# Lead head of a selective-scan kernel: u moved out by token tile, 1+e through PSUM, other load and issue orders

## The chip, the cores and the metric

One Trainium2 chip, all 8 cores. Each core runs the same program on its own half of a sequence; the cores exchange nothing. The metric is device microseconds of the slowest core from the start of an execution to its end. In this document PE or TensorE, DVE or VectorE, ACT or ScalarE, POOL or GpSimd and SP or SyncE are the engines of a core.

## What is computed

The input x is (4, 1024, 512). Two pre-normalised residual blocks follow each other (here cut to what matters):

```python
def attn(x):                       # x: layer-normed input
    x_dbl = einsum('bld,ed->ble', x, W_xproj)          # 64 + 16 + 16 columns
    dlt, Bm, Cm = split(x_dbl)
    delta = softplus(einsum('blr,dr->bld', dlt, W_dt) + b_dt)
    A = -exp(A_log)                                     # 512 x 16
    # h = exp(delta*A) * h + delta*Bm*u ;  y = sum_n h*C, over 1024 tokens in order
    y = selective_scan(x, delta, A, Bm, Cm)
    return y + x * D_param
def ffn(x):                        # layer-normed again
    h = gelu(bitlinear(x, w_fc))   # rows quantised, weights ternary: sign(round(w / mean|w|)) * mean|w|
    return bitlinear(h, w_proj)
x = x + attn(layernorm(x)); x = x + ffn(layernorm(x))
```

## The kernel before, in words

A core owns 512 tokens. The scan needs the state at the end of the 512 tokens ahead of them, so each core also works out the other half's end state, from tokens handed over in reverse order. That is the *lead* (index 0 in the code), the core's own half is *own* (index 1). Channels lie in 4 tiles of 128 (`a` or `g`), tokens in 4 tiles of 128 (`t`). The program is written by engine, each with its list of instructions in a fixed order and explicit semaphores; an engine that waits holds everything behind the wait.

Four stages follow each other:

1. *Lead head.* SP loads x of the lead (`xl`, one DMA for each token tile), the projection weights `wx`, x of the own half (`xo`, two DMAs), then `wdt`, `b_dt`, `a_log`, `d_param` and the first pieces of the ffn weights (`raw`). VectorE takes the statistics of a tile (L1117, L1123), GpSimd makes the deviations `rs` (L460, L462), VectorE normalises (L1131), TensorE transposes all token tiles into banks by channel (L943), ScalarE moves each channel tile out as `ut` (L606), TensorE projects (`make_dc`, L846), ScalarE moves the result out as `dc` (L617), TensorE makes z for each channel tile (L866). Softplus of z is taken as max(z,0) + ln(1+exp(-|z|)) with a correction: with e = exp(-|z|), r = (1+e)-1 and e-r make up for what 1+e loses by rounding. ScalarE takes |z| and e (L626, L630) and later the logarithm (L638), VectorE takes r (`one_plus`, L1137), the correction is on VectorE for two tiles and on GpSimd for two (L1142, L467), VectorE adds max(z,0) (`positive`, L1150) and the logarithm (L1157) and takes prefix sums of delta (`delta_sums`, L1168). GpSimd multiplies by u (L478), TensorE transposes that (L876), ScalarE moves it out (`evac_dut`, L644). While TensorE waits it runs transposes of the identity matrix (`keep_warm`, L295). Own x is normalised on VectorE in between.
2. *Lead steps.* 64 steps (16 states times 4 channel tiles). ScalarE takes a decay exp(A * prefix sum) for each (L653, L661), VectorE multiplies it by an input term and sums into one column of `hst` (L1251, L1248). For 48 steps TensorE fills a PSUM bank with the input term (L902, three banks in turn); for the 16 *direct* steps (`POOL_STEPS`) GpSimd makes it in SBUF (L500), and ScalarE's decay goes into a single PSUM bank `da_direct`, which is free only when VectorE's direct step before has ended. Between the steps, at step numbers of a hand-made table `AT`, stand pieces of work for the own half (u, projection, softplus, delta*u) and for the ffn weights: sums of magnitudes (L602, L1173), rounding, signs. ScalarE may run 8 decays ahead of VectorE.
3. *Own scans*, 64 prefix scans on VectorE (L1277) with GpSimd products (L544) and TensorE transposes.
4. *The ffn.*

## Time and profile before

| | us |
|---|---|
| median of 3 runs (255.62 to 255.92) | 255.91 |
| the profiled execution's own time | 255.99 |
| its span, first to last instruction, slowest core (core 3) | 254.2 |
| spans of all cores | 252.8 to 254.2 |
| busy share of the span: PE, DVE, ACT, POOL | 90%, 85%, 77%, 67% |
| stages on core 3: first lead step on VectorE, first own scan | 35.55, 95.94 |

Times in rows of the trace are microseconds from the first instruction. A row of the timeline gives start, duration, engine, line, operation, output <- inputs, shapes, how many in a row were merged (x4), and in brackets the engine's idle time before it with the one that ended it. PEld are TensorE's weight loads. PEclk is the clock granted to TensorE as a share of 2.4 GHz. A busy share is an average over the whole run; stages have different limits, so a change to one stage is read in that stage.

### The profile page before, as it was taken

What the parts mean: (1) busy time and instruction counts of PE and PEld (TensorE: products, weight loads), DVE (VectorE), ACT (ScalarE), POOL (GpSimd) and SP (SyncE); (2) the same over time, 40 slices, a digit from 0 to 9 for tenths busy, and PEclk for the clock granted to TensorE, in tenths of its full rate; (3) what the DMA queues carried; (4) which work ended last, traced back from release to release, by engine and by line L of the source; (5) the groups of instructions that cost most, each with busy time, mean ns of one, the idle gap of its engine ahead of it and who ended that gap; (6) DMA issues with size and microseconds to landing.
All of it is one profiled execution on the core that took longest, in us unless ns stands there. A gap on an engine that the chain in (4) does not pass through costs nothing. (4 is left out here: it accounts for less than half of the span.)

```text
span 254.2 us, 4597 instructions; the slowest of 8 cores (252.8 to 254.2 us)
## 1 busy us (share of the span) xinstructions
PE 228.4 (90%) x1600; PEld 178.9 (70%) x1600; DVE 215.9 (85%) x361; ACT 195.6 (77%) x315; POOL 169.7 (67%) x190
## 2 busy tenths in 40 slices
PE   5689879999779986999999989988999988999995
PEld 5538778888669975889897977866754435555574
DVE  2679987878999798999999999999998899879431
ACT  2149699899998999999978969979338899875210
POOL 3332989998699806898999998987368881041000
PEclk9999999999999998899999999999999999999999
DMA  6899500001910469910000000000000000001111
GB/s 158 255 308 315 180 3 3 6 0 39 248 48 3 165 166 295 309 59 0 3 3 0 3 0 3 0 0 1 4 0 0 3 0 1 0 3 41 41 42 43
DMA packets 4672, 17.47 MB, mean 69 GB/s; under 512 B 1237, under 2 KB 1493, under 8 KB 2986
## 3 DMA queue, kind: packets, MB, share of 16 engines
q1 hardware_dynamic: 4650, 17.18, 22.8%
q8 instruction: 13, 0.21, 0.3%
q14 instruction: 9, 0.07, 0.1%
HBM read 16.09 MB, written 1.09 MB: 68 GB/s over the span
## 5 line engine op out<-in xcount | busy, mean ns | idle before, releaser
L544 POOL TENSOR_TENSOR pp<-hh,cb 128x512 f32<-128x512 f32 (+1 forms) x62 | 73.4, 1215 | 19.5 <-DVE hh L1277 18.4
L653 ACT ACTIVATE w<-delta,neg_a 128x512 f32<-128x512 f32 x64 | 45.1, 717 | 6.3 <-DVE hh L1277 6.3
L932 PE MATMUL y<-ident,pp 128*128 128x128 f32 x256 | 42.6, 285 | 6.7 <-POOL pp L544 3.8
L1277 DVE TENSOR_TENSOR_SCAN hh<-w,hst,aux 128x512 f32<-128x512 f32 (+1 forms) x40 | 42.8, 1100 | 1.4 <-PE aux L902 0.8
L932 PEld LDWEIGHTS y<-ident,pp 128*128 128x128 f32 x256 | 28.9, 144 | 15.7 <-POOL pp L544 11.3
L1277 DVE TENSOR_TENSOR_SCAN hh<-w,hst,dbu 128x512 f32<-128x512 f32 (+1 forms) x32 | 37.0, 1194 | 1.3 <-PE dbu L910 0.8
L902 PE MATMUL dbu<-bs,dut 128*128 128x128 f32 x256 | 32.1, 277 | 2.3 <-DVE w L1251 2.2
L673 ACT ACTIVATE bs<-dut,bt 128x512 f32<-128x512 f32 x48 | 34.0, 715 | 0.0
L902 PEld LDWEIGHTS dbu<-bs,dut 128*128 128x128 f32 x256 | 30.5, 192 | 4.9 <-issue 3.8
L653 ACT ACTIVATE w<-dsum,neg_a 128x512 f32<-128x512 f32 x48 | 31.7, 710 | 0.0
L1017 PE MATMUL y<-w,delta 128*128 128x512 f16 x128 | 29.4, 379 | 1.5 <-DVE delta L1338 1.5
L1065 PE MATMUL aux<-w,cb 128*128 128x512 f16 (+1 forms) x128 | 26.8, 352 | 0.0
L1251 DVE SCALAR_TENSOR_TENSOR w<-w,dbu 128x512 f32<-128x512 f32 x32 | 21.5, 685 | 5.0 <-PE dbu L902 4.1
L1017 PEld LDWEIGHTS y<-w,delta 128*128 128x128 f16 x128 | 12.3, 98 | 15.1 <-DVE delta L1338 2.4
L500 POOL TENSOR_TENSOR pp<-work_lead,hh 128x512 f32<-128x512 f32 x16 | 21.2, 1339 | 0.0
L902 PE MATMUL aux<-bs,dut 128*128 128x128 f32 x128 | 17.2, 277 | 2.2 <-DVE w L1251 2.1
L1065 PEld LDWEIGHTS aux<-w,cb 128*128 128x128 f16 x128 | 12.5, 98 | 9.0
L902 PEld LDWEIGHTS aux<-bs,dut 128*128 128x128 f32 x128 | 15.7, 192 | 3.6 <-issue 3.6
L910 PE MATMUL aux<-ident,bs 128*128 128x128 f32 x104 | 16.6, 274 | 0.6 <-DVE hh L1277 0.6
L793 ACT ACTIVATE cb<-y 128x512 f16<-128x512 f32 x12 | 7.0, 592 | 10.9 <-PE y L1048 10.9
L910 PE MATMUL dbu<-ident,bs 128*128 128x128 f32 x88 | 14.4, 287 | 1.0 <-ACT bs L673 1.0
L486 POOL TENSOR_TENSOR bs<-ident,bt 128x512 f32<-128x512 f32 x12 | 12.5, 1044 | 3.2 <-ACT bt L621 3.2
(184 smaller groups left out, 462.7 us busy)
## 6 DMA issues: line engine op xcount, KB each, us to landing
cb<-in_w_pieces SPq DMA_DIRECT2D x4, 1024.0 KB, 9.2
cb<-c_dram SPq DMA_DIRECT2D x4, 1024.0 KB, 6.5
xl<-in_x_lead SPq DMA_DIRECT2D x4, 256.0 KB, 4.4
xo<-in_x_own SPq DMA_DIRECT2D x2, 512.0 KB, 9.5
hh<-b_dram SPq DMA_DIRECT2D x1, 1024.0 KB, 7.8
work_lead<-in_w_pieces SPq DMA_DIRECT2D x1, 1024.0 KB, 8.1
dsum<-in_w_pieces SPq DMA_DIRECT2D x1, 1024.0 KB, 10.5
xl<-in_w_pieces SPq DMA_DIRECT2D x1, 1024.0 KB, 13.4
```

The lines of the kernel that those rows point to most:

```text
L486: nc.gpsimd.tensor_tensor(lead_dg[:, j] if c == LEAD else dg[:, j % 2], ident[:, :].unsqueeze(1).to_broadcast([P, NT, P]), bt[:, c, :, n:n ...
L500: nc.gpsimd.tensor_tensor(pp[:, k % 4], work[LEAD][:, a * CH:(a + 1) * CH], b_wide[:, n - DIRECT[0]], ALU.mult).then_inc(direct_done, 1)
L544: nc.gpsimd.tensor_tensor(pp[:, r % 4, lo:hi], hh[:, r % 4, lo:hi], cb[:, n // per, n % per * CH + lo:n % per * CH + hi], ALU.mult).then_i ...
L653: nc.scalar.activation(da[:, g % DA], source, ACT.Exp, scale=neg_a[:, a, n:n + 1]).then_inc(exp_ready, 1)
L673: nc.scalar.activation(bs[:, m % BS, t * D:(t + 1) * D], dut[:, OWN, t], ACT.Copy, scale=bt[:, OWN, t, n:n + 1]).then_inc(bs_ready, 1)
L902: i = nc.tensor.matmul(fill[bank_of(f)][:, t * P:(t + 1) * P], dut[:, c, t, a * P:(a + 1) * P], lead_dg[:, j, t] if c == LEAD else dg[:, j ...
L910: i = nc.tensor.transpose(fill[bank_of(f)][:, t * P:(t + 1) * P], bs[:, m % BS, t * D + a * P:t * D + (a + 1) * P], ident[:, :])
L932: i = nc.tensor.matmul(y[:, t, a * P:(a + 1) * P], pp[:, r % 4, t * P:(t + 1) * P], ident[:, :], is_transpose=True, start=(s == 0), stop=( ...
L1017: m = nc.tensor.matmul(zb[:, k], part[:, i, a * P:(a + 1) * P], w1[:, a, k * 512:(k + 1) * 512], start=(v == 0 and a == 0), stop=(v == 1 a ...
L1065: m = nc.tensor.matmul(acc[:, cols], part[:, i % 2, q * P:(q + 1) * P], w2[:, q, cols], start=(k == 0 and v == 0 and a == 0), stop=(k == H ...
L1251: nc.vector.scalar_tensor_tensor(da[:, i % DA], da[:, i % DA], 1.0, fill[bank_of(k)], ALU.mult, ALU.mult, accum_out=hst[:, s:s + 1]).then_ ...
L1277: nc.vector.tensor_tensor_scan(hh[:, r % 4, lo:hi], da[:, (STEPS + s) % DA, lo:hi], fill[bank_of(fill_of_own[r])][:, lo:hi], hst[:, s:s + ...
```

## The change

What it does:

- The lead's u is transposed and moved out by token tile instead of channel tile; the projection is done in two halves of 256 tokens; the normalisation of tiles 2 and 3 no longer waits for both statistics. The deviations of the lead are made by ScalarE (logarithm, then exponential with -0.5).
- For the lead's correction ScalarE writes 1+e into a PSUM bank (`plus_one`), and VectorE makes (that - 1) - e in one operation (`excess`), subtracted later; `one_plus` and the correction of the lead go, on VectorE and GpSimd.
- The sum of magnitudes of the first weight piece is made by VectorE in two halves, at steps 1 and 9, instead of ahead of the softplus; ScalarE's three sums are all placed in the steps.
- `wdt` and `b_dt` are loaded ahead of own x. A_log and D_param have semaphores of their own; the exponential of A moves in front of the move of `dc`, the skip diagonal on GpSimd from the head to step 51.
- Warm-up transposes 30 to 24 (plus 8 and 4 between the token tiles), the keep-warm run 68 to 28.
- The lead's instructions are interleaved anew on all engines, and the table `AT`, `POOL_STEPS` and `DIAG_AT` have new numbers.

```diff
-    STAT_PARTS = [(LEAD, 0, NT // 2), (LEAD, NT // 2, NT), (OWN, 0, NT)]
+    STAT_PARTS = [(LEAD, 0, 2), (LEAD, 2, 3), (LEAD, 3, 4), (OWN, 0, NT)]
+    PART_OF = [0, 0, 1, 2]
-    WARM_UP, WARM_DELTA, WARM_FFN = 30, 68, 26
+    WARM_UP, WARM_DELTA, WARM_FFN = 24, 28, 26
+    WARM_TILES = [0, 8, 4]
-    POOL_STEPS = [4, 6, 8, 10, 11, 13, 16, 19, 22, 26, 35, 38, 44, 48, 50, 57]
+    POOL_STEPS = [5, 6, 7, 9, 11, 13, 15, 19, 22, 26, 34, 37, 40, 42, 54, 62]
     AT = dict(
-        pe_ut0=7, pe_ut1=8, pe_ut2=8, pe_ut3=8, pe_dc0=9, pe_dc1=10, pe_dc2=10, pe_dc3=13, pe_bt=17, pe_z0=19,
-        pe_z1=20, pe_z2=25, pe_z3=27, pe_gamma=12, pe_dut0=53, pe_dut1=55, dve_r0=27, dve_z0=33, dve_r1=30, dve_z1=35,
-        dve_gamma=12, act_lead_dut0=0, act_lead_dut1=0, act_lead_dut2=2, act_lead_dut3=2, act_ut0=8, act_ut1=9,
-        act_dc=14, act_bt=18, act_z0=24, act_e0=27, act_z1=31, act_e1=31, act_ln=35, act_dut0=61, act_dut1=61, abs3=1,
-        round0=27, round1=28, round2=46, round3=63, sign0=29, sign1=30, sign2=49, sign3=56, corr0=32, corr1=34, du0=48,
-        du1=52, ln0=38, ln1=46,
+        pe_ut0=4, pe_ut1=5, pe_ut2=5, pe_ut3=7, pe_dc0=9, pe_dc1=10, pe_dc2=13, pe_dc3=14, pe_bt=18, pe_z0=22,
+        pe_z1=22, pe_z2=22, pe_z3=26, pe_gamma=16, pe_dut0=52, pe_dut1=55, dve_r0=23, dve_z0=32, dve_r1=30, dve_z1=42,
+        dve_gamma=15, abs0=9, abs0b=1, abs1=1, abs2=6, skip_dg=51, act_lead_dut0=0, act_lead_dut1=1, act_lead_dut2=2,
+        act_lead_dut3=2, act_ut0=7, act_ut1=10, act_dc=18, act_bt=20, act_z0=26, act_e0=26, act_z1=28, act_e1=31,
+        act_ln=37, act_dut0=57, act_dut1=62, abs3=1, round0=28, round1=39, round2=42, round3=52, sign0=37, sign1=30,
+        sign2=55, sign3=53, corr0=41, corr1=42, du0=43, du1=58, ln0=37, ln1=48,
     )
-    DIAG_AT = [None, None, 8, 11, 11, 17, 21, 21, 24, 33, 39, 54]
+    DIAG_AT = [None, None, 4, 4, 9, 17, 22, 27, 27, 41, 43, 56]
...
+        plus_bank = [y[:, 3], y[:, 0], y[:, 3], y[:, 3]]
...
(SP)
-                for p in range(PAIRS):
-                    sp.dma_start(xo[:, 2 * p:2 * p + 2], x_own_t[:, 2 * p:2 * p + 2]).then_inc(xo_in[p], 16)
                 sp.wait_ge(id_ready, 4)
                 sp.dma_start(wdt[0:R, :], wdt_t).then_inc(w_in, 16)
                 sp.dma_start(wdt[ONE:ONE + 1, :], b_dt).then_inc(w_in, 16)
-                sp.dma_start(neg_a[:, :, :], a_log).then_inc(w_in, 16)
-                sp.dma_start(dpar[:, :], d_param).then_inc(w_in, 16)
+                for p in range(PAIRS):
+                    sp.dma_start(xo[:, 2 * p:2 * p + 2], x_own_t[:, 2 * p:2 * p + 2]).then_inc(xo_in[p], 16)
+                sp.dma_start(neg_a[:, :, :], a_log).then_inc(a_in, 16)
+                sp.dma_start(dpar[:, :], d_param).then_inc(d_in, 16)
...
(GpSimd)
-                for k in range(len(STAT_PARTS)):
-                    rstd(k)
+                rstd(len(STAT_PARTS) - 1)
                 pool.wait_ge(id_ready, 5)
-                skip_diagonal()
                 diagonal(LEAD, 0, LEAD_DIAG[0])
-                for g in (2, 3):
-                    correction(LEAD, g)
-                for g in (0, 1):
-                    du(LEAD, g)
+                du(LEAD, 0)
+                du(LEAD, 1)
                 diagonal(LEAD, 1, LEAD_DIAG[1])
                 for g in (2, 3):
                     du(LEAD, g)
                 for i, ((n, a), pool_turn, k) in enumerate(lead_steps):
+                    if i == AT["skip_dg"]:
+                        skip_diagonal()
...
(ScalarE)
+                def rstd(k):
+                    c, lo, hi = STAT_PARTS[k]
+                    act.wait_ge(mv_ready, k + 1)
+                    nc.scalar.activation(rs[:, c, lo:hi], mv[:, c, lo:hi, 1], ACT.Ln, bias=ln_eps[:, 0:1]).then_inc(ve_ready, 1)
+                    act.wait_ge(ve_ready, k + 1)
+                    nc.scalar.activation(rs[:, c, lo:hi], rs[:, c, lo:hi], ACT.Exp, scale=-0.5).then_inc(rs_ready, 1)
+                def evac_lead_ut(t):
+                    act.wait_ge(ut_full, t + 1)
+                    nc.scalar.activation(ut[:, LEAD, :, t * P:(t + 1) * P], y[:, t].rearrange("p (a t) -> p a t", a=ND),
+                                         ACT.Copy).then_inc(ut_ready, 1)
+                def plus_one(g):
+                    act.wait_ge(e_ready, g + 1)
+                    if g == 0:
+                        act.wait_ge(ut_ready, NT)
+                    if g >= 2:
+                        act.wait_ge(corr_ready, g - 1 if g == 2 else g)
+                    nc.scalar.activation(plus_bank[g], work[LEAD][:, g * CH:(g + 1) * CH], ACT.Identity, bias=1.0).then_inc(plus_ready, 1)
...
                 nc.scalar.preload_act_table_set("natural_log_exp_and_others")
-                for g in range(ND):
-                    evac_ut(LEAD, g)
+                act.wait_ge(const_ready, 6)
+                rstd(0)
+                evac_lead_ut(0)
+                evac_lead_ut(1)
+                rstd(1)
+                rstd(2)
+                evac_lead_ut(2)
+                evac_lead_ut(3)
+                act.wait_ge(a_in, 16)
+                nc.scalar.activation(neg_a[:, :, :], neg_a[:, :, :], ACT.Exp).then_inc(a_ready, 1)
                 evac_dc(LEAD)
-                for g in range(2):
-                    abs_z(LEAD, g)
-                    exp_z(LEAD, g)
+                abs_z(LEAD, 0)
+                exp_z(LEAD, 0)
+                plus_one(0)
+                abs_z(LEAD, 1)
+                exp_z(LEAD, 1)
                 evac_bt(LEAD)
-                for g in range(2, ND):
-                    abs_z(LEAD, g)
-                    exp_z(LEAD, g)
-                act.wait_ge(w_in, 4 * 16)
-                nc.scalar.activation(neg_a[:, :, :], neg_a[:, :, :], ACT.Exp).then_inc(a_ready, 1)
-                for g in range(ND):
-                    log_z(LEAD, g)
-                magnitudes(ABS_BY_ACT[0])
-                magnitudes(ABS_BY_ACT[1])
+                plus_one(1)
+                log_z(LEAD, 0)
+                abs_z(LEAD, 2)
+                exp_z(LEAD, 2)
+                log_z(LEAD, 1)
+                plus_one(2)
+                abs_z(LEAD, 3)
+                exp_z(LEAD, 3)
+                log_z(LEAD, 2)
+                plus_one(3)
+                log_z(LEAD, 3)
+                evac_dut(LEAD, 0)
...
(TensorE)
+                def lead_dc(h):
+                    pe.wait_ge(wx_in, 16)
+                    pe.wait_ge(ut_ready, 2 * h + 2)
+                    half = slice(h * HALF_CH, (h + 1) * HALF_CH)
+                    for a in range(ND):
+                        i = nc.tensor.matmul(fill[3][0:ONE, half], wx[:, a], ut[:, LEAD, a, half],
+                                             start=(a == 0), stop=(a == ND - 1))
...
                 for t in range(NT):
                     pe.wait_ge(u_ready, t + 1)
                     for a in range(ND):
-                        i = nc.tensor.transpose(y[:, a, t * P:(t + 1) * P], work[LEAD][:, t * D + a * P:t * D + (a + 1) * P], ident[:, :])
-                        if t == NT - 1:
-                            i.then_inc(ut_full, 1)
-                for a in range(ND):
-                    make_dc(LEAD, a)
+                        i = nc.tensor.transpose(y[:, t, a * P:(a + 1) * P], work[LEAD][:, t * D + a * P:t * D + (a + 1) * P], ident[:, :])
+                    i.then_inc(ut_full, 1)
+                    if t < NT - 1:
+                        keep_warm(fill[0], WARM_TILES[t])
+                    if t == 2:
+                        lead_dc(0)
+                lead_dc(1)
...
-                keep_warm(y[:, ND - 1], WARM_DELTA)
+                pe.wait_ge(bt_ready, 1)
+                keep_warm(y[:, 1], WARM_DELTA)
...
(VectorE)
+                def excess(g):
+                    dve.wait_ge(plus_ready, g + 1)
+                    nc.vector.scalar_tensor_tensor(corr[LEAD][:, span(LEAD, g)], plus_bank[g], -1.0, work[LEAD][:, span(LEAD, g)],
+                                                   ALU.add, ALU.subtract).then_inc(corr_ready, 1)
...
-                for t in range(NT):
+                stats(LEAD, 0)
+                stats(LEAD, 1)
+                aggregate(0)
+                normalise(LEAD, 0)
+                normalise(LEAD, 1)
+                for t in (2, 3):
                     stats(LEAD, t)
-                    if t % 2 == 1:
-                        aggregate(t // 2)
-                for t in range(NT):
+                    aggregate(t - 1)
                     normalise(LEAD, t)
...
-                magnitudes(ABS_BY_DVE[0])
...
-                one_plus(LEAD, 0)
...
+                excess(0)
                 positive(LEAD, 0)
+                excess(1)
+                add_ln(LEAD, 0)
+                delta_sums(0)
                 positive(LEAD, 1)
...
+                add_ln(LEAD, 1)
+                excess(2)
+                delta_sums(1)
+                positive(LEAD, 2)
+                add_ln(LEAD, 2)
+                excess(3)
+                positive(LEAD, 3)
+                add_ln(LEAD, 3)
+                delta_sums(2)
+                delta_sums(3)
```

## Rows read from the trace of the kernel before

**Rows 1.** The cores: span and mean granted TensorE clock of each.

```profile
core 0: 253.3 us, clock 1.000
core 3: 254.2 us, clock 0.992
```

**Rows 2.** Timeline of VectorE, first own scan, core 0 and then core 3.

```profile
96.03 1.28 DVE L1277 TENSOR_TENSOR_SCAN hh<-w,hst,dbu 128x512 f32<-128x512 f32 x1 [0.29 <-PE dbu L910]
...
95.94 2.45 DVE L1277 TENSOR_TENSOR_SCAN hh<-w,hst,dbu 128x512 f32<-128x512 f32 x2 [0.32 <-PE dbu L910]
```

**Rows 3.** Stretches, core 0 then 3: length, busy (x instructions) by engine, PEclk, DMA, GB/s.

```profile
100.00:103.30 3.30, 2.57 (x20) 2.15 (x20) 3.23 (x3) 3.30 (x7) 3.30 (x3) 1.00 1.04 310
...
100.00:103.30 3.30, 3.25 (x15) 3.25 (x16) 2.35 (x3) 3.30 (x6) 3.30 (x3) 0.50 0.99 298
```

**Rows 4.** Stretch from the move of dc to the first own scan, columns as before.

```profile
16.44:95.94 79.50, 71.59 (x549) 63.45 (x550) 70.25 (x167) 72.47 (x109) 61.21 (x44) 1.00 0.36 106
```

**Rows 5.** Waits of ScalarE from 16 to 96: in total, times, longest.

```profile
ACT aux L661 <- DVE pp L1248: 2.8, 5, 0.9
ACT dut L644 <- PE y L876: 2.6, 3, 1.5
```

**Rows 6.** Timeline of the head, up to the projection's move out.

```profile
5.61 0.25 DVE L1123 BATCH_NORM_AGGREGATE mv<-st 128x2 f32<-128x6 f32 x2
...
12.76 3.64 PE L846 MATMUL aux<-ut,wx 128*96 128x512 f32 x8 [0.45 <-ACT ut L606]
...
16.44 0.59 ACT L617 ACTIVATE dc<-aux 96x512 f32<-96x512 f32 x1 [2.36 <-PE aux L846]
16.65 1.04 POOL L454 TENSOR_TENSOR skip_dg<-ident,dpar 128x512 f32<-128x512 f32 x1
```

**Rows 7.** ScalarE: durations of a 128x1 copy (min/median/max ns); the four moves of u.

```profile
L758 ACT ACTIVATE hst<-hh x8: 185/186/203, 170.9 to 176.1; 128x1 f32<-128x1 f32 x8
...
12.02 2.07 ACT L606 ACTIVATE ut<-y 128x512 f32<-128x512 f32 x4 [10.02 <-PE y L943]
```

**Rows 8.** Timeline of TensorE: warm-up and keep-warm transposes.

```profile
2.58 5.98 PE L295 MATMUL dbu<-ident 128*128 128x128 f32 x30 [2.58 <-POOL ident L442]
...
22.02 7.59 PE L295 MATMUL y<-ident 128*128 128x128 f32 x68
```

**Rows 9.** ScalarE: first |z| and e, six decays in a row, durations of a magnitude sum.

```profile
18.31 0.60 ACT L626 ACTIVATE delta<-dbu 128x512 f32<-128x512 f32 x1 [1.28 <-PE dbu L866]
18.95 0.63 ACT L630 ACTIVATE work_lead<-delta 128x512 f32<-128x512 f32 x1
...
82.76 3.77 ACT L653 ACTIVATE w<-dsum,neg_a 128x512 f32<-128x512 f32 x6
...
L602 ACT ACTIVATE w<-cb x3: 1893/1894/1898, 25.3 to 33.0; 128x2048 f16<-128x2048 f32 x3
```

**Rows 10.** VectorE in the head: timeline, and the durations of the additions of the logarithm.

```profile
19.26 2.27 DVE L1173 TENSOR_REDUCE wsum<-cb 128x1 f32<-128x2048 f32 x1
...
23.70 0.68 DVE L1150 SCALAR_TENSOR_TENSOR delta<-dbu,delta 128x512 f32<-128x512 f32 x1
...
28.67 2.33 DVE L1168 TENSOR_TENSOR_SCAN dsum<-y,delta 128x512 f32<-128x512 f32 x2
...
35.55 0.66 DVE L1251 SCALAR_TENSOR_TENSOR w<-w,dbu 128x512 f32<-128x512 f32 x1
...
L1157 DVE TENSOR_TENSOR delta<-delta,pp x4: 677/680/1768, 26.4 to 32.7; 128x512 f32<-128x512 f32 x4
```

**Rows 11.** Own x: its second pair's statistics, the issue of wdt, a stretch's DMA rate.

```profile
13.62 1.29 DVE L1117 BATCH_NORM_STATS2 st<-xo 128x6 f32<-128x512 f32 x2 [0.24 <-DMA xo<-in_x_own]
...
4.09 1.98 SPq L397 DMA_DIRECT2D wdt<-in_wdt_t  x1
...
5.00:13.60 8.60, 6.62 (x38) 5.40 (x38) 5.64 (x13) 1.58 (x4) 2.20 (x4) 1.00 0.90 259
```

**Rows 12.** Timeline of TensorE: two fills of a bank in a row.

```profile
37.19 2.02 PE L902 MATMUL dbu<-bs,dut 128*128 128x128 f32 x16
```

More of the change, by code:

```diff
@@ L697, in _ @@
                     for g in range(ND):
-                        if i == AT[f"act_lead_dut{g}"]:
+                        if g > 0 and i == AT[f"act_lead_dut{g}"]:
                             evac_dut(LEAD, g)
@@ L703, in _ @@
                         evac_bt(OWN)
-                    for j in ABS_BY_ACT[2:]:
+                    for j in ABS_BY_ACT:
                         if i == AT[f"abs{j}"]:
@@ L1230, in _ @@
                         if i == AT[f"dve_r{p}"]:
-                            one_plus(OWN, p)
-                        if "corr" in OWN_BY_DVE and i == AT[f"corr{p}"]:
-                            correction(OWN, p)
+                            one_plus(p)
                         if i == AT[f"dve_z{p}"]:
```

79 lines of the change are left out of this document (35 added, 44 removed).

## The prediction, made before the changed kernel was run

> **What bounds the kernel now.** I read the cores first: the slowest is core 3 with 254.2 us, core 0 takes 253.3 [rows 1]. The first scan of the own half starts at 96.03 us on core 0 and at 95.94 on core 3 [rows 2], so what follows takes 157.3 and 158.3. The 0.9 between them is TensorE's clock: from 100 to 103.3 core 3 is granted 0.50 (the 1.2 GHz level) where core 0 is granted 1.00 (2.4 GHz) [rows 3]. Nothing behind the first scan is edited except indices, so the question is when that scan starts, and every microsecond there is one at the end.
>
> The busy row of the stretch from the lead's projection (its move out of PSUM starts at 16.44) to the first scan (95.94) is next: ScalarE is busy 72.47 of 79.50, TensorE 71.59, VectorE 70.25 [rows 4]. None of them is alone at the limit; ScalarE is fullest, with 7.03 idle. Its waits say where: 2.8 at direct steps (five, for VectorE's step before), 2.6 for the transposes of delta*u [rows 5], and 1.3 for the first z [rows 9]. I therefore keep a ledger of ScalarE: the start of the scan moves by what is added to its busy time, less what goes out of its idle time, if the two other full engines keep up.
>
> **Part 1, up to the projection.** Before, the statistics of the first two lead tiles are ready at 5.86; the deviations follow on GpSimd, VectorE takes all four statistics before it normalises, the projection runs from 12.76 for 3.64, and the move starts at 16.44 [rows 6]. After, ScalarE takes two small operations instead: 0.19 each by a 128x1 copy [rows 7], with hand-offs about 0.5 (bounds 0.4 and 0.8), so tiles 0 and 1 are normalised by 7.4. TensorE is not free then: 30 warm-up transposes last 5.98 from 2.58 [rows 8], 24 last 4.8 to 5.1, to 7.4 to 7.7. Tile 0 is transposed at 7.7, and moved by 9.0, tile 1 by 9.5 (four moves of 512 columns take 2.07, so 0.49 from one to the next [rows 7]). ScalarE issues in order, and the second deviation stands behind both moves: 9.8 instead of about 8.7. Tile 2 is normalised by 10.4, then tile 3's statistics, a third deviation (11.7) and its normalisation (12.3) follow. On TensorE tile 2's transposes, 4 warm-ups and the first half of the projection end at 13.05 (half of eight passes of 0.43 is 1.72), and tile 3 stands behind that: transposed 13.7, moved 14.4, second half 14.5 to 16.4. **The move of dc starts at 16.45, against 16.44: the earlier start of the head is given back in order of issue.** If a half costs more than 1.72, at most the full 3.64, this is up to 1.9 later; I take 1.72 because the columns streamed are halved. The exponential of A now stands in front of dc and waits for its load. No row shows that landing; GpSimd's skip diagonal, which waits for the same group, starts at 16.65 [rows 6], so dc loses 0 to 0.45; I take 0, since the same bytes lie ahead of it.
>
> **Part 2, delta of the lead.** The old r = (1+e)-1 took VectorE or GpSimd two operations; now ScalarE writes 1+e into PSUM and VectorE does one. Four operations of 128x512 on ScalarE: an absolute value takes 0.60 and the exponential after it 0.63 [rows 9], decays of the same size follow each other at 0.61 ((3.77-0.72)/5 [rows 9]). I take 0.62, together **+2.5** (bounds 2.1 and 2.9). VectorE's operation reads PSUM and SBUF, as the 0.68 one does [rows 10]. Placed in the new order: |z0| 18.3, e0 19.0, 1+e0 19.65 to 20.3; log3 ends at 27.9, the first move of delta*u follows at once. VectorE: four such operations, four of max (0.61 from one to the next), four additions (0.60), four prefix sums (two take 2.33 [rows 10], 1.13 each) and two short waits from 20.35 on end at 33.1, against 35.55 for its first step before [rows 10]. So VectorE gains 2.4, but the magnitude sum of 2.27 [rows 10] that filled a hole in the head now stands in the steps in two halves: net nothing. The additions can meet GpSimd's work: one took 1.77, its median is 0.68 [rows 10], so 0 to 1.1 each; I take 0, GpSimd's product starts only after each addition.
>
> Two covers are thin here. 1+e of group 3 shares a PSUM bank with group 2, so it waits for VectorE's operation on group 2, which I have ending at 26.65 for a ScalarE free at 26.7: any delay of VectorE goes straight into ScalarE. And VectorE stands behind the own half's normalisation, whose x is now issued behind the projection weights. Before, the second pair's statistics start at 13.62 [rows 11]; 0.13 MB more ahead of it is 0.5 at the rate of this stretch [rows 11], the normalisation ends about 19.3 (without the diagonal beside it), 1.05 ahead of need. If each of the two weight loads holds SP for the 1.98 that the first one takes now [rows 11], x is 4 late and ScalarE loses up to 2.9. I take 0: the long issue looks like a full queue, and in the new place the queue holds 1 MB less, the two loads of x.
>
> **Part 3, the 64 lead steps.** ScalarE's other sums (1.89 each [rows 9]) all stand in the steps now, two at step 1, one at step 6. They move inside the ledger and add nothing to its busy time, but they hold the decays behind them. From 28.45: decay 0, the second move, two sums to 33.2, decay 1, the last two moves to 35.0, decay 2. TensorE's third fill needs these moves: it starts at 34.6. A fill is 0.89 (two take 2.02 with the tail [rows 12]), and from there TensorE is full to about 60, but for 1.1 in front of the own projection, which waits for ScalarE's move at step 7. Idle time that stays: 1.3 for the first z; 0.1 for 1+e; four direct steps (9 to 15) at 0.1 to 0.3, together 0.7, because the sum at step 6 and the two own moves now lie between direct steps; 0.7 at step 28, where |z| of the own pair waits for TensorE's last z, placed behind fill 25; 0.6 at steps 40 and 42. **Sum 3.4 of 7.03.**
>
> The other engines: GpSimd reaches the own correction (step 41) near 60, VectorE needs it at 66. VectorE waits 2.9 at step 23 for the own e of step 26, and from step 43 on is fed by TensorE, eighteen fills of 0.89 with three banks ahead; I have its last step end at 94.3. ScalarE ends its first own decay at 94.6, so neither sets a later time. The skip diagonal goes from the head to step 51 on GpSimd, which has room there.
>
> **Sum.** Busy 72.47 + 2.5 - 0.2 (the exponential of A moved ahead) = 74.75; idle 3.4; together 78.2 against 79.5: **the first scan starts 1.3 earlier**, near 94.6. Against the profiled execution's own 255.99 that is **254.7**. The median of the runs is 255.91, 0.08 below; I don't shift for it. About 0.5 us (0.2%) is what a measurement of this kernel can tell from no change.
>
> **Rivals.** *TensorE's clock falls in the hand-over.* The keep-warm run, 68 transposes over 7.59 from 22.02 to 29.6 [rows 8], is cut to 28 and ends near 25.2. From there to 34.6 TensorE has only four groups of transposes and two fills, some 3.5 us of work in 9.4. The trace has one fall: behind the gaps in TensorE's work at the change to the own scans core 3 had 0.50 for 3.3 us, and core 0, with the same gaps, kept 1.00 [rows 3]. The Trainium skill, page "TensorE: Matmul & The Clock Gate", section "HAM oscillation — how this bites in real kernels", says that groups of matmuls with long enough waits between them are each begun at the half rate; by that rule the change would pay this toll where it cut the keep-warm. Here it would fall on the fills of steps 2 to 4: up to 3.3 us at half pace, 1.6 lost on TensorE, of which the wait of 1.1 at the own projection gives part back; ScalarE then waits at its second direct step. That is 0.6 to 1.6, middle 1.2, and one core suffices, as the slowest counts: **255.9**, no change. Against it: the cores that pay here need not be those that pay at 100, so part of it hides behind the 0.9 that core 3 pays today.
>
> *ScalarE's waits are moved, not removed.* A direct step needs ScalarE's decay in a single PSUM bank, and that needs VectorE's direct step before it; VectorE in turn has more in the steps (the two half sums). If ScalarE keeps 5.3 or more of its idle time there, the 2.3 added decide: with all 7.03 the stretch is 81.8, 2.3 longer, 258.3; with 6 it is **257.0**, slower. For it speaks that the waits at direct steps are the largest row today [rows 5], and that each of my placements assumes no further delay; against it, that 2.6 at the first moves plainly goes, since ScalarE is later there than TensorE.
>
> *More goes than I count.* If the waits at steps 28 to 42 vanish too, and no core falls to 0.50 around 100, it is 253.3 or so.
>
> **How the numbers follow.** Forecast as worked (253.9 to 255.3) 0.46; more gained, 0.08; the clock, 0.22; an even outcome by small delays of VectorE or of the own x, 0.05; ScalarE's waits moved, 0.19. So faster 0.54, same 0.27, slower 0.19. The range leaves out the far ends of the gain and of the slower case: 253.4 to 257.2.
>
> **What would show it.** In the profile after: the move of dc at 16.2 to 16.7 (much earlier: the order of issue costs less than I say; later: the load of A or the half projection); 1+e at 0.6 each and the fourth not waiting; VectorE's first step near 33; ScalarE's idle time up to the first scan near 3.4; the first scan near 94.6. A granted clock under 1 between 31 and 38 makes the first rival, an idle time over 5 the second. I am wrong if the scan starts at or after 95.9 on most cores, or if a stretch behind it changes its length by more than the 0.9 of the clock.

## The result, and the profile after

The changed kernel takes 257.88 us (median of four runs, 257.53 to 257.96) against 255.83 beside it: a ratio of 1.0079, 95% interval 1.0061 to 1.0096. It is **0.8% slower**, where I forecast 254.7. The profiled execution took 257.53, its slowest span is 255.7 (core 4) and its shortest 252.7 (core 6). The cores of before lay 1.4 apart, those of after lie 3.0 apart, so the first question is what the slow ones have that core 6 has not.

The cores after (beside [rows 1]):

```profile
core 0: 255.2 us, clock 0.987
core 4: 255.7 us, clock 0.979
core 6: 252.7 us, clock 1.000
```

VectorE's first own scan after, core 0, core 4, core 6 (beside [rows 2]):

```profile
97.69 2.45 DVE L1334 TENSOR_TENSOR_SCAN hh<-w,hst,dbu 128x512 f32<-128x512 f32 x2
...
97.84 1.28 DVE L1334 TENSOR_TENSOR_SCAN hh<-w,hst,dbu 128x512 f32<-128x512 f32 x1
...
95.42 2.45 DVE L1334 TENSOR_TENSOR_SCAN hh<-w,hst,dbu 128x512 f32<-128x512 f32 x2
```

Behind the scan core 6 needs 157.3, as core 0 did before, and core 4 157.9. So the time is lost ahead of the scan, and in two ways. On core 4 it is TensorE's clock in the hand-over, the stretch from about 24 to 42 in which TensorE transposes delta*u and makes the first fills. Stretches of core 4 and then core 6 (columns as in [rows 3]):

```profile
34.00:38.00 4.00, 3.35 (x16) 3.38 (x17) 1.71 (x5) 4.00 (x8) 4.00 (x4) 0.50 0.00 0
38.00:42.00 4.00, 4.00 (x29) 4.00 (x29) 2.00 (x6) 1.82 (x3) 2.14 (x3) 0.73 0.00 0
100.00:104.00 4.00, 3.11 (x16) 2.83 (x16) 3.91 (x4) 4.00 (x8) 4.00 (x5) 0.70 1.04 305
...
34.00:38.00 4.00, 3.50 (x31) 3.53 (x32) 2.98 (x8) 4.00 (x7) 4.00 (x4) 1.00 0.00 0
```

In 34 to 38 core 4 runs 16 matmuls where core 6 runs 31, and in 38 to 42 its ScalarE has only 1.82 of work. The third fill and its neighbours on TensorE, core 4 and then core 6, ahead of them core 6's keep-warm (beside [rows 8] and [rows 12]):

```profile
21.36 3.22 PE L301 MATMUL y<-ident 128*128 128x128 f32 x28
...
31.84 0.66 PE L925 MATMUL y<-ident,work_lead 128*128 128x128 f32 x4 [1.44 <-POOL work_lead L483]
34.65 2.04 PE L951 MATMUL aux<-bs,dut 128*128 128x128 f32 x8 [2.15 <-POOL bs L491]
36.48 3.62 PE L951 MATMUL dbu<-bs,dut 128*128 128x128 f32 x16
...
34.50 1.13 PE L951 MATMUL aux<-bs,dut 128*128 128x128 f32 x8 [1.91 <-POOL bs L491]
35.47 1.95 PE L951 MATMUL dbu<-bs,dut 128*128 128x128 f32 x16
```

The gaps ahead of the third fill differ little (2.15 and 1.91), but core 4 comes out of its gap at half pace. On cores 1, 2, 3, 5 and 7 this gap is shorter, 1.1 to 1.5, and they too need 1.66 to 2.05 for the eight matmuls that core 6 does in 1.13: the length of this one gap does not decide. Seven of the eight cores show a clock under 1.00 between 30 and 42, and four (0, 3, 4 and 7) again between 96 and 106. What a fall in the hand-over costs goes with how long it lasts. On cores 1, 2, 3 and 5, back at 0.98 or more in 38 to 42, the scan lies 80.2 to 80.3 behind the move of dc; on cores 7 and 4, at 0.81 and 0.73 there, 81.5 and 82.15; on core 6 79.64.

On core 0 it is something else. Its dc is the latest of the eight (16.81), and its scan lies 80.88 behind that, 1.2 more than core 6's. VectorE's r = (1+e)-1 of the own first pair, and GpSimd beside it, core 0 and then core 6:

```profile
57.09 3.41 DVE L1189 TENSOR_SCALAR dut<-xl 128x1024 f32<-128x1024 f32 x1 [3.05 <-ACT xl L645]
...
56.76 1.97 POOL L311 TENSOR_SCALAR cb<-cb,inv_gam 128x2048 f32<-128x2048 f32 x1
58.69 1.26 POOL L505 TENSOR_TENSOR pp<-work_lead,hh 128x512 f32<-128x512 f32 x1
...
56.86 1.38 DVE L1189 TENSOR_SCALAR dut<-xl 128x1024 f32<-128x1024 f32 x1 [3.05 <-ACT xl L645]
...
55.69 2.00 POOL L311 TENSOR_SCALAR cb<-cb,inv_gam 128x2048 f32<-128x2048 f32 x1
57.63 1.74 POOL L505 TENSOR_TENSOR pp<-work_lead,hh 128x512 f32<-128x512 f32 x1
```

The same instruction takes 3.41 or 1.38. On core 0 it starts 0.3 into GpSimd's rounding, and ends 0.55 after the product behind that rounding; on core 6 it starts 1.2 into the rounding and ends 0.55 after it, and the product is the one that is longer (1.74 against 1.26). The second r, which found GpSimd standing still, took 0.69 on every core; before the change the first took 0.80 to 0.84.

The stretch from dc to the scan on core 6, whose clock does not fall, and ScalarE's waits in it (beside [rows 4] and [rows 5]):

```profile
15.78:95.42 79.64, 67.78 (x510) 59.08 (x510) 68.58 (x165) 74.87 (x113) 56.51 (x42) 1.00 0.35 115
...
ACT aux L686 <- DVE pp L1305: 1.4, 2, 1.0
ACT delta L641 <- PE dbu L912: 1.3, 1, 1.3
ACT w L605 <- DMA cb<-in_w_pieces: 0.7, 1, 0.7
ACT dut L641 <- PE y L912: 0.4, 1, 0.4
ACT y L655 <- DVE delta L1195: 0.3, 1, 0.3
```

79.64 against 79.50 in [rows 4]: even on the core that loses least, the changed path from dc on is no shorter. The head's small operations and 1+e on ScalarE, core 6 (beside [rows 6] and [rows 9]):

```profile
8.60 0.30 ACT L614 ACTIVATE rs<-mv,ln_eps 128x1 f32<-128x1 f32 x1
8.93 0.20 ACT L616 ACTIVATE rs<-rs 128x1 f32<-128x1 f32 x1
...
15.78 0.59 ACT L632 ACTIVATE dc<-aux 96x512 f32<-96x512 f32 x1 [1.95 <-PE aux L885]
18.94 0.60 ACT L655 ACTIVATE y<-work_lead 128x512 f32<-128x512 f32 x1
```

VectorE where [rows 10] had it, core 6:

```profile
32.71 0.66 DVE L1308 SCALAR_TENSOR_TENSOR w<-w,dbu 128x512 f32<-128x512 f32 x1
...
33.29 1.21 DVE L1228 TENSOR_REDUCE wsum<-cb 128x1 f32<-128x1024 f32 x1
```

Its first lead step starts at 32.71 (35.02 to 35.73 before), its second own r at 64.49 (64.27 to 65.00 before): 2.3 or more gained by step 0 and all of it given back by step 30, where the two half sums (2.4), and a wait of 3.05 for the own e, now stand.

### The profile page after: what moved, and what is told of

The parts are those of the page before. It is cut to its first block and busy times, and to the rows that moved or that the text cites. A ratio compares the mean times of both kernels' runs of the same rounds, so it can differ in the third digit from the quotient of the medians.

```text
span 255.7 us, 4552 instructions; the slowest of 8 cores (252.7 to 255.7 us)
## 1 busy us (share of the span) xinstructions
PE 226.9 (89%) x1574; PEld 178.2 (70%) x1574; DVE 214.4 (84%) x360; ACT 199.5 (78%) x325; POOL 162.4 (64%) x184
## 5 line engine op out<-in xcount | busy, mean ns | idle before, releaser
L951 PE MATMUL dbu<-bs,dut 128*128 128x128 f32 x256 | 34.1, 286 | 0.9 <-DVE w L1308 0.6
L951 PEld LDWEIGHTS dbu<-bs,dut 128*128 128x128 f32 x256 | 32.2, 201 | 3.1 <-issue 2.4
L951 PE MATMUL aux<-bs,dut 128*128 128x128 f32 x128 | 18.2, 287 | 6.4 <-DVE w L1308 4.2
L951 PEld LDWEIGHTS aux<-bs,dut 128*128 128x128 f32 x128 | 16.5, 200 | 8.9 <-issue 6.5
## 6 DMA issues: line engine op xcount, KB each, us to landing
xl<-in_x_lead SPq DMA_DIRECT2D x4, 256.0 KB, 4.0
```

The source lines that it names most:

```text
L951: i = nc.tensor.matmul(fill[bank_of(f)][:, t * P:(t + 1) * P], dut[:, c, t, a * P:(a + 1) * P], lead_dg[:, j, t] if c == LEAD else dg[:, j ...
```

## The experiments

Two theories at first. C: the clock in the hand-over made a gain into a loss. S: the new order itself is longer. All runs stand beside runs of the kernel before on the same chip (255.83 to 256.0 us). "Keep-warm" is a run of transposes whose result nobody reads.

**Keep-warm back into the hand-over.**

```diff
                 lead_dut(0)
+                keep_warm(y[:, 1], 14)
                 lead_dut(1)
...
                         lead_dut(2)
+                        pe.wait_ge(dut_ready, 2)
+                        keep_warm(y[:, 1], 12)
                         lead_dut(3)
+                        pe.wait_ge(z_ready, 3)
+                        keep_warm(fill[2], 16)
```

> The kernel after, with keep-warm transposes put back into the three gaps of the hand-over (14 between the transposes of delta*u of group 0 and 1, 12 between those of group 2 and 3, 16 ahead of the third fill); all else as after. Theory C (TensorE's clock fell in the hand-over, and that alone turned the gain into a loss): the granted clock stays 1.00 between 30 and 42 on all cores, the first own scan starts at 95.2 to 95.8 on every core as it did on core 6 after (95.42), where after had up to 97.84; cores that fall near 100 still pay 0.9, so the time is 255.0 to 255.6, against 257.9 after. Rival S (the new order itself is longer, by waits of ScalarE and VectorE, and the clock only goes with it): the first scan stays near 96.5 to 97.8 and the time is 257.5 to 258.2.

Measured: 258.39 (ratio 1.0108, 1.0079 to 1.0138), above the ranges of both theories. The clock did stay at 1.00 from 24 to 60 on all cores, and three cores (2, 4 and 7) came to 253.2 to 253.5 as C says. But on the other five r took 2.88 to 3.27 and their spans are 255.6 to 256.5. C is right about the clock and wrong that it is all. With the clock whole, most cores come to r earlier and so earlier in GpSimd's rounding:

```profile
56.05 3.27 DVE L1194 TENSOR_SCALAR dut<-xl 128x1024 f32<-128x1024 f32 x1 [3.05 <-ACT xl L645]
```

That is core 6, which had r at 1.38 in the change. In the traces of the change, of this run and of the next, r takes 1.35 to 1.38 where it starts at most 0.83 before the end of the rounding, and 2.66 to 3.41 where it starts 0.89 or more before it: one core of the change, five here, six in the next. So curing the one disturbance brings more cores into the other.

**The same, and keep-warm at the start of the own scans.**

```diff
                         pe.wait_ge(dut_ready, ND + PAIRS)
+                        keep_warm(y[:, 0], 14)
                     pe.wait_ge(*prod_of[r])
```

> As the run with the warm gaps, and 14 more keep-warm transposes ahead of the first gather of the own scans, where TensorE waits 1.7 for GpSimd's first product. Theory C: no clock under 1.00 near 100 either, so the slowest core loses its 0.9 there: every core like core 6 after (span 252.7), time 254.3 to 254.8. Rival S: no better than the run with the warm gaps alone, and if the transposes delay the first gather, 0.2 to 0.5 slower than it.

Measured: 257.87 (1.0076, 1.0060 to 1.0093), no gain on the change. The fall near 100 is gone on all cores; six cores have r at 2.66 to 3.30, cores 3 and 5 at 1.36 and 1.35 (spans 253.1 and 252.8). On core 2 r is followed by a gap on TensorE and by a fall of the clock in the next stretch; r of core 2, its gap, its clock, and r of core 5:

```profile
56.77 3.26 DVE L1195 TENSOR_SCALAR dut<-xl 128x1024 f32<-128x1024 f32 x1 [3.05 <-ACT xl L645]
...
60.78 1.13 PE L951 MATMUL aux<-bs,dut 128*128 128x128 f32 x8 [2.42 <-DVE w L1314]
...
62.00:66.00 4.00, 4.00 (x24) 4.00 (x23) 2.44 (x9) 4.00 (x8) 1.48 (x2) 0.58 0.02 4
...
56.98 1.35 DVE L1195 TENSOR_SCALAR dut<-xl 128x1024 f32<-128x1024 f32 x1 [3.05 <-ACT xl L645]
```

So r costs twice: 1.9 of VectorE, and on cores 1, 2 and 4 another fall of the clock behind it. The prices can be read between the cores of this run: the scan lies 79.6 to 79.8 behind dc with the short r (cores 3 and 5), 80.9 with the long r and no fall (0, 6 and 7), 82.4 to 82.5 with both (1, 2 and 4). Cores 0 and 6 have the same gap on TensorE (2.34 and 2.45) without the fall.

**The kernel before with the short keep-warm alone, and with the own-scan keep-warm alone.**

```diff
-    WARM_UP, WARM_DELTA, WARM_FFN = 30, 68, 26
+    WARM_UP, WARM_DELTA, WARM_FFN = 30, 28, 26
```

> The kernel before with one part of the change alone: the keep-warm run ahead of the first transposes of delta*u cut from 68 to 28. Theory C: TensorE idles from about 25 to 30 and the granted clock falls to 0.5 somewhere between 31 and 40 on some cores or most; the fills there take 1.95 for one instead of 1.0 and the slowest core gets 0.8 to 2 longer: 256.6 to 257.8. Rival S: the transposes computed nothing and stand beside work of VectorE, so nothing changes: 255.6 to 256.1.

> The kernel before with only the 14 keep-warm transposes ahead of the first gather of the own scans. Theory C: the fall to 0.50 at 100 to 103 that cores 2, 3 and 7 had is gone, and with it the 0.9 by which their stretch behind the first scan is longer: 254.8 to 255.3. Rival S: that difference between cores has another cause and stays, 255.6 to 256.1.

Measured: 256.62 (1.0023, 1.0011 to 1.0034) and 255.32 (0.9976, 0.9966 to 0.9986). In the profiled execution of the first (257.49, the longest of twelve) the clock fell on every core between 24 and 38, yet seven of them stayed at 252.3 to 254.2; only core 6, the one still at 0.63 from 34 to 38, came to 255.6. The own-scan keep-warm took the fall at 100 from all cores (spans 252.9 to 253.5). Core 6 of the first run, core 3 of the second:

```profile
30.00:34.00 4.00, 3.38 (x15) 2.98 (x16) 4.00 (x7) 1.71 (x4) 3.25 (x4) 0.52 0.07 27
34.00:38.00 4.00, 3.70 (x20) 3.50 (x20) 3.41 (x6) 3.45 (x6) 4.00 (x4) 0.63 0.01 4
...
100.00:103.30 3.30, 2.62 (x20) 2.15 (x20) 3.20 (x3) 3.30 (x7) 3.30 (x3) 1.00 1.00 295
```

What one part of the change costs alone is thus 0.6, at the lower edge of what I expected; the 14 transposes at the own scans gain 0.7 on the kernel before, at the upper edge.

**r later, with and without keep-warm.** A new theory, P: what stretches r is GpSimd's work.

```diff
-    ... dve_r0=23, ...
+    ... dve_r0=28, ...
```

> As the run with keep-warm in both places, and VectorE's own r = (1+e)-1 of the first pair moved from step 23 to step 28 (before had it at 27). Theory P (besides the clock, VectorE's r at step 23 meets GpSimd's rounding and product: there it takes 1.35 on cores 3 and 5 but 2.7 to 3.3 on the other six, and these end 0.8 to 3 us later): r takes 0.7 to 0.9 on all cores, its wait of 3.05 is gone, all spans come within 1 us of each other at 252 to 253, the time is 253.8 to 254.6. Rival Q (the length of r is a consequence of cores being early, and what they lose returns at another place, GpSimd's correction coming later still): 255.5 to 258.

> The kernel after with only r of the own first pair moved from step 23 to 28, no keep-warm added. If clock and port add up as separate prices, the port's 1.9 is gone and the clock's stay: cores that fall to 0.5 in the hand-over and again near 100 still pay up to 2.4 and 0.9, less the part that VectorE's 3.05 of waiting gave: 255.5 to 257. If only the port counted: as with keep-warm, 253.8 to 254.6. If only the clock counted: as after, 257.5 to 258.

Measured: 257.75 (1.0062) and 259.0 (1.0117). r is 0.69 on all cores of both, its wait of 3.05 is gone, and nothing is won; 259.0 is above all three figures that I had given for it. In the first, r comes 3 later (59.99 on core 1) and VectorE waits 2.10 for TensorE in its place. On all cores of both the next operations of VectorE on SBUF, the two that make the signs of the weights, now take 2.4 and 1.42 in place of 1.22 and 0.69; TensorE stands 3.29 near 65, and in the first the clock falls there on cores 0 and 5. So P's size holds for r, and rival Q for the time.

**The head's order, and a magnitude sum later** (both on the late r with keep-warm).

```diff
                 rstd(0)
+                rstd(1)
                 evac_lead_ut(0)
                 evac_lead_ut(1)
-                rstd(1)
                 rstd(2)
```

> As the run with keep-warm and the late r, and in the head ScalarE computes the second deviation ahead of the two moves of u (it stood behind them). Theory of the order of issue: tile 2 is normalised 0.7 earlier and the move of dc starts 0.6 to 0.8 earlier (15.1 to 15.3 where the same core had 15.9); if the lead path from dc on is rigid, the first scan and the time follow by 0.5 to 0.7: 253.2 to 253.9. Rival: another limit stands right behind (the own x and its normalisation, the load of A, GpSimd's products), and the time stays within 0.2 of the run without it.

> As the run with keep-warm and the late r, and one of the two magnitude sums of ScalarE at step 1 moved to step 4. Ledger of ScalarE (my prediction's): its busy time stays, only the wait of 0.7 to 0.9 for the fourth piece of weights goes, so the first scan comes 0 to 0.7 earlier. Rival, TensorE and VectorE as the bound: the third fill starts 2.6 earlier, at about 32, TensorE is full from there, and the first scan comes 0.7 to 1.5 earlier. If the hold is only moved to the direct steps, nothing: within 0.2.

Measured: 257.16 (1.0040) and 257.45 (1.0054). With the second deviation first dc starts at 15.26 to 15.82 on seven cores (16.36 to 16.87 without). Over all kernels of this document with the changed head, dc starts at 15.46 in the mean of the six that issue the second deviation first and at 16.26 in the eleven that do not, so the order of issue was worth the 0.6 to 0.8 that I said. The time follows by 0.6. In the profiled execution (259.13, the longest of seven) core 3 is the slowest (257.3), where ScalarE waited 2.72 at step 1 for the fourth piece of weights:

```profile
32.90 1.91 ACT L605 ACTIVATE w<-cb 128x2048 f16<-128x2048 f32 x1 [2.72 <-DMA cb<-in_w_pieces]
```

The later sum (`abs3` 1 to 4) is inconclusive on its question: the third fill did not move (18.4 behind dc, as without), since the 16 transposes that I had put ahead of it held it; the second r came 50.1 behind dc in place of 49.2.

**GpSimd's correction first** (r back at step 23), this with two head edits, this without keep-warm, and this with 1.4 us less on ScalarE.

```diff
-    ... corr0=41 ...
+    ... corr0=39 ...
```

The second adds the head's order and `abs2=1, abs3=6`; the last sums only a quarter of the columns of one piece and leaves the rest out of the weights' scale.

> The kernel after with keep-warm in both places, r of the own first pair back at step 23, and GpSimd's correction of that pair issued ahead of its second rounding (its step 39 in place of 41), so that GpSimd stands still when VectorE makes r. Theory P (VectorE's r is stretched by whatever GpSimd has queued, a rounding of 2.0 and a product of 1.3): r takes 0.7 to 0.9 on all cores where it took 1.35 to 3.3, no core waits 2.4 on TensorE near 60, so no fall of the clock there either; from the move of dc to the first scan 79.0 to 79.6 on every core, time 254.0 to 255.0. Rival Q (what moving r to step 28 showed: the same loss comes back as another wait): 257 to 258.

> As the run with the correction first, and two more edits: the second deviation of the head ahead of the two moves of u, and ScalarE's sums at steps 1 and 6 exchanged, so that the piece of weights that lands last (ScalarE waited 0.7 to 2.7 for it at step 1) is summed last. If the lead path from dc on is rigid, the first scan comes 0.6 to 1.2 earlier than without the two: 253.2 to 254.2. If another limit stands behind them, within 0.3 of the run without them.

> The kernel after with nothing but the correction issued first (no keep-warm added). It takes away the port's part and leaves the clock's. If the clock on the slowest core is what set the time of after (its core 4 had r at 1.37 and two falls of the clock): 256.6 to 257.6. If the port's part was as large on the slowest core: 255.0 to 256.3.

> As the run with the correction first, but ScalarE sums only a quarter of the columns of its first piece of weights at step 1, which takes 0.5 in place of 1.9 (so the scale of the weights is not the reference's; the run only asks what 1.4 us of ScalarE are worth). Ledger of ScalarE: the first scan comes 1.4 earlier than without the cut, 252.7 to 253.7. TensorE as the co-limit (it has no idle time between 41 and 59): the third fill starts earlier by as much, but TensorE's own order gives back part: 0.5 to 1.0 earlier. VectorE or GpSimd as the limit: 0 to 0.3.

Measured: 257.6 (1.0068), 256.26 (1.0009, 0.9998 to 1.0021), 258.91 (1.0118), 257.8 (1.0067). By its time the first is Q's (257 to 258), and the third lies above both of its ranges and 1.0 above the change itself. r is 0.69 on every core of all four, and again the loss came back: the rounding that now stands behind the correction meets the signs, which take about 2.3 and 1.42 on every core of all four, and on five cores of the first the clock falls behind them. Core 5 with the correction first, then core 5 of the run with both keep-warms:

```profile
62.01 2.29 DVE L321 TENSOR_SCALAR w<-cb 128x2048 f16<-128x2048 f32 x1
64.33 1.42 DVE L323 TENSOR_SCALAR w<-w 128x2048 f16<-128x2048 f16 x1
...
62.71 1.22 DVE L321 TENSOR_SCALAR w<-cb 128x2048 f16<-128x2048 f32 x1
63.97 0.69 DVE L323 TENSOR_SCALAR w<-w 128x2048 f16<-128x2048 f16 x1
```

That is P at another instruction, not Q's other limit. Of the 1.4 taken from ScalarE nothing reached the end: its next sum waited 0.5 to 2.1 for the same fourth piece (1.50 on core 6, the slowest), so this run does not say what 1.4 of ScalarE are worth. The two head edits were worth 1.3, a little more than I expected, from a level that was too high.

**GpSimd's order as a whole**, so that GpSimd waits both when VectorE makes the first r and when it does the signs and the second r: with keep-warm, without, and with keep-warm and the two head edits.

```diff
-    corr0=41, corr1=42, round1=39, DIAG_AT = [..., 27, 41, 43, 56]
+    corr0=37, corr1=40, round1=28, DIAG_AT = [..., 27, 42, 43, 56]
```

> The kernel after with keep-warm in both places, and GpSimd's own-half work in another order: both first roundings together (its step 28), the correction of the first pair at step 37 and of the second at 40, each ahead of the products that stood in front of it, one diagonal a step later. So GpSimd waits for VectorE both when VectorE makes r of the first pair and when it does the signs and r of the second (with the correction alone moved, r took 0.69 but the two sign operations behind it took 2.29 and 1.42, against 1.22 and 0.69 on an undisturbed core). Theory P (GpSimd's work stretches VectorE's operations on SBUF, wherever they meet): r 0.7 to 0.9, signs 1.2 and 0.7 on all cores, second r 47.4 to 48.2 after the move of dc (49.2 with the correction alone moved), TensorE's gap near 65 under 2, no fall of the clock there, time 253.8 to 254.8. Rival Q (any gain between the two r is taken by another limit): 256.5 to 258.

> The kernel after with GpSimd's order alone, no keep-warm added. The port's part is gone, the clock's falls in the hand-over (1 to 2.4 on most cores) and near 100 (0.6 to 0.9) stay: 255.2 to 256.8. If the two only add up on the slowest core as far as they fall together, it lies 1.0 to 2.5 above the run with keep-warm.

> GpSimd's order and keep-warm in both places, and in the head the second deviation ahead of the moves of u, and ScalarE's sums at steps 1 and 6 exchanged. If the path from dc on is rigid, dc at 15.0 to 15.6 (it was 16.0 to 16.9 without) carries through: 252.6 to 253.8. If the own x or another limit stands behind: as the run without the two edits, within 0.3.

Measured: 256.5 (1.0028, 1.0012 to 1.0044), 258.01 (1.0067, 1.0047 to 1.0087) and 255.43 (0.9975, 0.9964 to 0.9986). r takes 0.69 to 0.82 in all three, the signs behind it 1.22 and 0.69; with keep-warm the second r starts 47.5 to 48.3 behind dc, and no clock falls. So it is shown that GpSimd's work stretches r and these signs. For the time all three lie above what P gave: by 1.7, 1.2 and 1.6, and 256.5 is at the lower end of Q. Without keep-warm the clock fell on all eight cores between 24 and 42. With it the trace says where the time still goes (TensorE, core 0 with keep-warm, then the signs of the second pair, core 1):

```profile
86.05 1.09 PE L934 MATMUL y<-ident,xl 128*128 128x128 f32 x8 [1.74 <-POOL xl L483]
...
84.72 2.05 DVE L321 TENSOR_SCALAR w<-cb 128x2048 f16<-128x2048 f32 x1
86.81 1.64 DVE L323 TENSOR_SCALAR w<-w 128x2048 f16<-128x2048 f16 x1
```

The own product of the second pair now comes late from GpSimd, and it and the product behind it meet the second signs: about 2.05 and 1.65 on every core of all three, where the change as it was made has 1.27 to 1.29 and 0.69. The same collision has moved once more.

**That product earlier**, the same without keep-warm in the hand-over, and with less of it.

```diff
-    ... skip_dg=51 ... du1=58
+    ... skip_dg=62 ... du1=55
```

> As the run with GpSimd's order, keep-warm and both head edits, and on GpSimd the skip diagonal moved from step 51 to 62 and the second pair's product of delta and u from 58 to 55. In the run without these two TensorE waited 1.74 for that product near 85 and ScalarE 1.50 behind it, so that the second r came 1.2 earlier but the scan only as before. If that wait is all that took it back: from dc to the first scan 78.3 to 79.0 (80.1 without), spans 251.5 to 252.5, time 253.4 to 254.3. If another limit stands behind it: 254.9 to 255.6, as without.

> The same without the keep-warm in the three gaps of the hand-over; the 14 transposes at the start of the own scans stay. The port's part, GpSimd's waits and the fall near 100 are gone, so what is left is the clock in the hand-over alone: 0.5 on most cores from 34 to 38, on the slowest one longer, r later by 1 to 2.4 there: 1.0 to 2.2 us above the run with keep-warm. If the clock is hidden by ScalarE's waits: within 0.4 of it.

> The same with 11 in place of 16 keep-warm transposes ahead of the third fill, which otherwise end 0.5 after ScalarE's move that the fill waits for. If TensorE limits the steps that follow (no idle time from 41 to 59): 0.2 to 0.5 less. If ScalarE does: no difference over 0.2; if the clock falls on some core for it, 0.5 to 1.5 more.

Measured: **254.88 (0.9968, 0.9955 to 0.9980)**, 255.71 (1.0001, 0.9988 to 1.0014) and 254.93 (0.9965, 0.9953 to 0.9977). The first is faster than before and by 3.0 faster than the change as it was made; of the two outcomes that I had named it is the lesser, with another limit behind the product. Most of its gain on before may not be the change's: the own-scan keep-warm alone brought the old kernel to 0.9976 (0.9966 to 0.9986), and the two intervals overlap. Without the hand-over's keep-warm it is 0.8 slower: nothing else is edited and the clock falls on all eight cores, so that is the clock's price here, a little less than I expected. The shorter keep-warm lets the third fill start 0.5 earlier, and nothing comes of it. The scan lies 79.8 behind dc, not 78.3 to 79.0. The wait for the product is gone, but the second signs are as long as in the three runs before; what they meet is now the skip diagonal, which I moved, and a product (core 1; undisturbed they take 1.27 and 0.69):

```profile
83.54 2.05 DVE L321 TENSOR_SCALAR w<-cb 128x2048 f16<-128x2048 f32 x1
85.63 1.66 DVE L323 TENSOR_SCALAR w<-w 128x2048 f16<-128x2048 f16 x1
```

An order in which they meet nothing of GpSimd's was not tried.

The four kernels that differ in the two causes, in us (own-scan keep-warm goes with the right column):

| | gaps as in the change | keep-warm |
|---|---|---|
| GpSimd's order as in the change | 257.88 | 257.87 |
| GpSimd's order new | 258.01 | 256.50 |

Either cause treated alone gives nothing, both together give 1.4. The table must not be read as if each step took one cause away and changed nothing else. Keep-warm alone takes the clock's fall away and brings r's stretch to six cores in place of one. GpSimd's new order alone takes r's stretch away and adds its own costs, the long second signs and the late product: its eight spans are 254.5 to 256.2, where the change had 252.7 to 255.7.

## Why the prediction was wrong, step by step

I had written that I am wrong if the scan starts at or after 95.9 on most cores: it starts at 96.16 to 97.84 on seven of eight, and at 95.42 on core 6. Three terms failed. ScalarE's idle time was put too low (3.4, measured 4.77 on core 6), so there was no gain to lose. The fall of the clock was made a rival at 0.22 and sized at most 1.6; it came on seven cores and cost 2.5 on the slowest. And r beside GpSimd's work was put at nothing.

- **"The earlier start of the head is given back in order of issue"**: right. dc starts at 15.39 to 16.81 after, 15.35 to 16.56 before; the means are 16.03 and 16.04. The half projection (1.94 of trace for my 1.72), and two small operations at 0.30 and 0.20, are within 0.2 of their terms. The runs that issue the second deviation first show the cause: there dc starts 0.8 earlier in the mean.
- **1+e and VectorE's first step**: right. 0.58 to 0.60 each, ScalarE busy 74.87 in the stretch (I had 74.75), VectorE's first step at 32.3 to 33.7 (33.1). The covers held, if barely: the two weight loads hold SP for 0.53 and 0.48, not 1.98 each, own x's second pair has its statistics at 14.51 on core 4 (13.62 in [rows 11]) and is normalised by 19.6, when VectorE is needed; the fourth 1+e waits 0.25.
- **"Sum 3.4 of 7.03"**: wrong. ScalarE kept 4.77 on the undisturbed core (79.64 less 74.87). The first z is 1.28, as I had it. What I missed: 0.68 at step 1 for the fourth piece of weights, which I never asked about though the sums were moved to where it lands; and 1.45 at steps 40 and 42, where I had 0.6. So the 1.3 of gain was none to begin with. The rival that ScalarE's waits are moved and not removed is half right here: 4.77 lies between my 3.4 and the 5.3 from which I let it decide. What holds this stretch stays open: in no variant of the change is it under 79.6 on any core, with the fourth piece summed later or with 1.4 less to sum either.
- **The clock, "0.6 to 1.6, one core suffices"**: the mechanism was right, but it was the main case and not the rival, and its size was too small. I gave it 0.22, because "the cores that pay here need not be those that pay at 100". Core 4 paid both: its scan lies 82.15 behind dc, 2.5 more than core 6's, and 0.6 behind the scan. I had at most 1.6 for the first, from 3.3 us at half pace; core 4 had 0.50 for all of 34 to 38 and 0.73 for the next 4. The Trainium skill, page "TensorE: Matmul & The Clock Gate", section "HAM oscillation — how this bites in real kernels", has groups of matmuls with long enough waits between them begin at the half rate each time; seven cores agree with it (0.50 to 0.73 in some stretch between 30 and 38), core 6 with nearly the same gaps does not (1.00). That the keep-warm is what was missing is shown by the two runs that put it back and by the last but one.
- **"The additions can meet GpSimd's work ... I take 0"**: the step that failed for want of a question. I had the row, 1.77 against 0.68 in [rows 10], and asked it of four additions only. The change also put r at step 23, beside a rounding and a product of GpSimd that it had just moved too. I counted VectorE's wait of 2.9 there (3.05 measured) as harmless and gave r behind it no price; it costs 0.7 to 2.7 more than r alone, and the long ones leave a gap on TensorE. The Trainium skill, page "SBUF — State Buffer", section "Who interferes with whom", says that "only the shared port pair causes contention, and it's an exclusive lock". The trace agrees that one engine stands while the other runs (r 0.69 beside an idle GpSimd, 1.35 to 3.41 beside a busy one; GpSimd's product 1.74 in place of 1.26). It also shows that the wait need not end with the instruction that was running: on core 0 GpSimd's next one went first.
- **"What follows the scan" is unchanged**: right, 157.3 on core 6, and 0.2 to 0.6 more where the clock falls near 100.
- Not in my list at all: before, VectorE's first step lay 19.1 to 20.4 behind dc, so a late dc was partly absorbed (step 0 spreads over 0.7 where dc spreads over 1.2). After, it lies 16.93 behind dc on every core, and a late dc goes straight into its core's scan (16.81 on core 0).
- Two sums among the rivals were off, without weight for the forecast: with 6 of idle time the second rival comes to 257.2, not 257.0, and the third, with both of its conditions, to 252.5, not 253.3.

## What to carry to other kernels

Where two engines have been seen to hold each other up, look up for each moved step which instruction of the other will be running at its new time, and do so for every operation of that kind, not only for those where the trace already shows the collision. Here the collision moved twice, from r to the first signs and from those to the second. With several cores, add the disturbances on the worst core and not on the mean one. A core that is freed of one disturbance arrives earlier and may meet another, so taking one away can show nothing until the other is gone too. A dummy run that keeps an engine at its clock is a step like any other; cutting it has the price of the next gaps.

## What I had not expected

A VectorE operation of 0.69 waited through a rounding of 1.97 and the product of 1.26 behind it (3.41), and on core 6, where it started 1.2 into its rounding and not 0.3, only through the rounding (1.38). The gaps at which the clock falls are no sure thing: in one execution nearly the same gaps gave 0.50 on core 4 and 1.00 on core 6. And the missing keep-warm costs 0.6 in the old order and 0.8 in the best of the new ones, while in the change itself putting it back gained nothing, as r was then stretched on more cores.
